# From unit 16: projecting queries and keys ahead of the scores, into two banks in turn

### Which function is being tuned?

```python
def reference(x, W_Q, W_K, W_V, W_O, router_w, router_b, expert_b):
    a = layernorm(x)
    q, k, v = (einsum('bsd,hed->bhse', a, W) for W in (W_Q, W_K, W_V))
    s = where(causal, -1e9, einsum('bhse,bhme->bhsm', q, k) / sqrt(128))
    z = einsum('bhsm,bhme->bhse', softmax(s), v)
    x = x + layernorm(einsum('bhse,hde->bsd', z, W_O))
    p = softmax(x @ router_w.T + router_b)
    top_w, top_i = top_k(p, 8)
    y = x * sum(top_w) + einsum('tk,tkh->th', top_w, expert_b[top_i])
    return x + layernorm(y)
```

### What was edited?

From iteration 16 (`LATER`) TensorE projects the queries and keys of U+2 first and then takes the scores of U+1. From unit 18 the even units are projected into `pT_ps`, the odd ones into `qk_ps`. ACT evicts the projection ahead of the exponentials, DVE inverts the sums of a unit at the head of the next iteration, and both orders are written as a second loop. The steps of the second half are put in other iterations. `pT_ps` no longer holds half of the last batch's output product, so tiles 6 and 7 both wait for all of `o_ps`. The last units are drained in another order. The diff is cut to these parts.

```diff
+LATER = HEADS
 X_TILE_AT = {2 * i - 3: i for i in range(2, TILES)}
-FINISH_FROM = {0: 16, 1: 22, 2: 32, 3: 38, 4: 48, 5: 54}
+FINISH_FROM = {0: 16, 1: 24, 2: 32, 3: 40, 4: 48, 5: 54}
...
-        def o_bank(b, a):
-            return pT_ps[:, 0:D] if b == B - 1 and a == 1 else o_ps[:, a * D:(a + 1) * D]
         def qk_bank(U):
-            return z_ps if U == 1 else qk_ps
+            if U == 1:
+                return z_ps
+            return pT_ps if U > LATER and U % 2 == 0 else qk_ps
...
-            return pT_ps if U < CROSSBAR[0] else qk_ps
+            return pT_ps if U < CROSSBAR[0] else qk_bank(U)
...
         probs_scaled = sem("probs_scaled")
+        last_probs_scaled = sem("last_probs_scaled")
         probs_high = sem("probs_high")
...
                     sp.dma_start(eb_sb[:, :], expert_b).then_inc(small_loaded, 16)
-            stores = {first + 13: e for e, first in FINISH_FROM.items()}
+            stores = {first + 14: e for e, first in FINISH_FROM.items()}
             for U in CROSSBAR:
...
             for e in range(TILES):
-                if FINISH_FROM.get(e, UNITS) + 13 not in CROSSBAR:
+                if FINISH_FROM.get(e, UNITS) + 14 not in CROSSBAR:
                     store(e)
...
-            STEPS = {2: ("attn rstd",), 3: ("residual",), 4: ("mid rstd",), 6: ("mix eps",), 9: ("mix rstd",),
-                     10: ("norm mix",), 11: ("output",)}
+            STEPS = {2: ("attn rstd",), 3: ("residual",), 4: ("mid rstd",), 7: ("mix eps",), 11: ("mix rstd",),
+                     12: ("norm mix",), 13: ("output",)}
...
                     token_rstd(X_TILE_AT[U])
-                for e, step in finish_steps(STEPS, U):
+                for e, step in finish_steps(STEPS, U + 1):
                     finish(e, step)
+            finish(5, "mix rstd")
             finish(6, "attn rstd")
...
             vo_high(5)
-            for U in range(1, UNITS):
+            for U in range(1, LATER):
                 sums_high(U - 2)
-                for e, step in finish_steps(STEPS, U):
-                    finish(e, step)
-                if U == UNITS - 1:
-                    sums_high(U - 1)
                 pT_high(U)
...
                 queries_keys_high(U + 2)
-                for e, step in finish_steps(STEPS_AT_END, U):
-                    finish(e, step)
                 if U - 3 in X_TILE_AT:
...
                 vo_high(U + 5)
-                if U > HEADS and U % HEADS == 1:
+            for U in range(LATER, UNITS):
+                sums_high(U - 2)
+                if U > HEADS and U % HEADS == 2:
                     copy_attention(U // HEADS - 1)
+                for e, step in finish_steps(STEPS, U):
+                    finish(e, step)
+                if U > LATER and U % 2 == 0:
+                    values_high(U // 2)
+                queries_keys_high(U + 2)
+                exponentials(U + 1)
+                pT_high(U)
+                for e, step in finish_steps(STEPS_AT_END, U):
+                    finish(e, step)
+            sums_high(UNITS - 2)
             sums_high(UNITS - 1)
...
-                return attn[:, e, :] if e < TILES - 2 else o_bank(B - 1, e % 2)
+                return attn[:, e, :] if e < TILES - 2 else o_ps[:, e % 2 * D:(e % 2 + 1) * D]
...
                     else:
-                        dve.wait_ge(o_summed, B + e % 2)
+                        dve.wait_ge(o_summed, B)
                     stats("attn", lane, attention(e))
...
-            STEPS = {2: ("attn stats", "attn moments"), 6: ("logits", "negate max"), 7: ("choose", "sum top"),
-                     9: ("mix",)}
-            STEPS_AT_END = {3: ("norm attn",), 4: ("mid stats", "mid moments"), 5: ("norm mid",),
-                            6: ("top", "strike"), 9: ("mix stats", "mix moments")}
+            STEPS = {2: ("attn stats", "attn moments"), 3: ("norm attn",), 4: ("mid stats", "mid moments"),
+                     5: ("norm mid",), 6: ("logits", "negate max"), 7: ("choose", "sum top"), 9: ("mix",),
+                     10: ("mix stats", "mix moments")}
+            STEPS_AT_END = {6: ("top", "strike")}
...
                         nc.vector.tensor_scalar(expos[:, s, P:PCOLS], expos[:, s, P:PCOLS], inv_sum[:, s, 1:2],
-                                                P_SCALE, ALU.mult, ALU.mult).then_inc(probs_scaled, 1)
+                                                P_SCALE, ALU.mult, ALU.mult).then_inc(last_probs_scaled, 1)
...
             later_weights_low(4)
-            for U in range(1, UNITS):
+            for U in range(1, LATER):
                 negate_scores(U + 1)
                 sums_low(U - 2)
-                if U == UNITS - 1:
-                    sums_low(U - 1)
                 pT_low(U)
...
                     values_low(U // 2)
-                for e, step in finish_steps(STEPS, U):
-                    finish(e, step)
                 invert_sums(U + 1)
...
                     centre_router()
+            for U in range(LATER, UNITS):
+                if U > LATER:
+                    invert_sums(U)
+                pT_low(U - 1)
+                sums_low(U - 2)
+                if U == LATER or (U % 2 and U > LATER + 1):
+                    values_low(U // 2)
+                for e, step in finish_steps(STEPS, U):
+                    finish(e, step)
+                negate_scores(U + 1)
+                queries_keys_low(U + 2)
                 for e, step in finish_steps(STEPS_AT_END, U):
                     finish(e, step)
+            pT_low(UNITS - 1)
+            sums_low(UNITS - 2)
+            finish(5, "mix stats")
+            finish(5, "mix moments")
             sums_low(UNITS - 1)
...
                 if not on_crossbar(U):
-                    pe.wait_ge(probs_scaled, U + 1)
-                    if U > 0:
+                    if U < UNITS - 1:
+                        pe.wait_ge(probs_scaled, U + 1)
+                    else:
+                        pe.wait_ge(last_probs_scaled, 1)
+                    if 0 < U < CROSSBAR[0]:
                         pe.wait_ge(pT_split, tensor_count(U) - 1)
...
                     pe.wait_ge(x_split, 2 * (b + 1))
+                    if U == LATER + 2:
+                        pe.wait_ge(pT_split, CROSSBAR[0])
                     for part, base in ((0, QW), (1, KW)):
...
                         for n, (i, j) in enumerate(SPLIT):
-                            first = h == 0 and n == 0 and (a == 0 or b == B - 1)
-                            last = nc.tensor.matmul(o_bank(b, a), z[i][:, s, a * P:(a + 1) * P], w[j][:, h, OW:OW + D],
+                            first = h == 0 and n == 0 and a == 0
+                            last = nc.tensor.matmul(o_ps[:, a * D:(a + 1) * D], z[i][:, s, a * P:(a + 1) * P], w[j][:, h, OW:OW + D],
                                                     start=first, stop=(h == HEADS - 1 and n == 2),
                                                     skip_group_check=True)
-                        if h == HEADS - 1 and (a == 1 or b == B - 1):
+                        if h == HEADS - 1 and a == 1:
                             last.then_inc(o_summed, 1)
...
             for U in range(1, UNITS - 1):
-                scores(U + 1)
-                turn_probs(U)
-                project_qk(U + 2)
-                add_head(U - 2)
+                if U < LATER:
+                    scores(U + 1)
+                    turn_probs(U)
+                    project_qk(U + 2)
+                    add_head(U - 2)
+                else:
+                    project_qk(U + 2)
+                    scores(U + 1)
+                    add_head(U - 2)
+                    turn_probs(U)
                 project_v(U // 2 + 1, U % 2)
...
                 values(U - 1)
+            turn_probs(UNITS - 1)
             add_head(UNITS - 3)
             values(UNITS - 2)
-            turn_probs(UNITS - 1)
             add_head(UNITS - 2)
```

### Where does the old version spend its time?

The page is one execution under the profiler, slowest core; times in us unless marked ns, Lnnn a source line. Parts: engine busy times, 40 slices in busy tenths (PEclk is TensorE's granted clock), DMA queues, the critical chain, the costliest instruction groups (busy, mean ns, idle before and its releaser), DMA issues.

```text
span 285.9 us, 7172 instructions
## 1 busy us (share of the span) xinstructions
PE 269.0 (94%) x2503; PEld 228.9 (80%) x2503; DVE 204.5 (72%) x687; ACT 165.9 (58%) x497; POOL 195.8 (68%) x365
## 2 busy tenths in 40 slices
PE   7979999999999999999999999999999999998661
PEld 7757898898888888788888888888888888886560
DVE  4888999998656767657566766666556685777475
ACT  3876787776556566466455565556555554666220
POOL 4399999962455866797577856897587766883172
PEclk9999999999999999999999999999999999999996
DMA  7994400000022321323212422123232312222001
GB/s 260 398 396 147 150 0 2 0 2 3 0 57 55 58 54 37 53 56 70 60 33 52 78 56 57 38 47 77 55 58 50 70 39 57 55 52 52 2 17 39
DMA packets 42563, 20.35 MB, mean 71 GB/s; under 512 B 38240, under 2 KB 40480, under 8 KB 42528
## 3 DMA queue, kind: packets, MB, share of 16 engines
q1 hardware_dynamic: 42528, 19.90, 27.5%
HBM read 9.60 MB, written 1.05 MB: 37 GB/s over the span
## 4 chain that ended last, share of the span: by engine, by line
PE 76%; POOL 11%; DVE 7%; issue 2%; ACT 2%; POOLq 0%; DVEq 0%
PE qk_ps L864 23%; PE o_ps L918 12%; PE v_ps L882 12%; PE z_ps L900 7%; PE s_ps L843 6%; PE s_ps L840 4%; PE z_ps L904 3%; POOL w_lo L384 2%; POOL expos L394 2%; PE z_ps L935 2%; POOL w_hi L378 2%; PE pT_ps L918 2%; POOL w_raw L376 1%; POOL expos L392 1%; PE aux_ps L828 1%
## 5 line engine op out<-in xcount | busy, mean ns | idle before, releaser
L864 PE MATMUL qk_ps<-xT_hi,w_hi 128*128 128x256 f16 x252 | 61.9, 273 | 0.0
L864 PE MATMUL qk_ps<-xT_lo,w_hi 128*128 128x256 f16 x252 | 61.9, 273 | 0.0
L392 POOL TENSOR_SCALAR expos<-expos,inv_sum 128x128 f32<-128x128 f32 x63 | 24.1, 383 | 52.7 <-DVE inv_sum L722 52.4
L707 DVE SCALAR_TENSOR_TENSOR qk_lo<-qk_ps,qk_hi 128x512 f16<-128x512 f32 x63 | 43.6, 692 | 14.1 <-ACT qk_hi L491 12.2
L482 ACT ACTIVATE expos<-neg_scores,neg_max 128x128 f32<-128x128 f32 x64 | 25.7, 401 | 47.4 <-DVE neg_max L688 45.4
L864 PE MATMUL qk_ps<-xT_hi,w_lo 128*128 128x256 f16 x252 | 48.1, 273 | 0.0
L403 POOL TENSOR_TENSOR probs<-expos,probs 128x384 f16<-128x384 f32 x47 | 43.4, 923 | 4.0
L504 ACT ACTIVATE z_hi<-z_ps 128x256 f16<-128x256 f32 x64 | 24.6, 384 | 33.3 <-PE z_ps L904 33.0
L686 DVE CUSTOM_DVE_ANT_0 neg_scores<-s_ps,mask 128x128 f32<-128x128 f32 x64 | 18.6, 291 | 35.2 <-PE s_ps L843 34.7
L491 ACT ACTIVATE qk_hi<-qk_ps 128x512 f16<-128x512 f32 x63 | 36.3, 576 | 0.6 <-PE qk_ps L864 0.6
L918 PE MATMUL o_ps<-w_hi,z_hi 128*128 128x256 f16 x112 | 31.1, 277 | 3.8 <-DVE z_lo L714 3.8
(11 more groups left out here) (166 smaller groups left out, 727.2 us busy)
## 6 DMA issues: line engine op xcount, KB each, us to landing
w_raw<-in_weights_dram SPq DMA_DIRECT2D x16, 512.0 KB, 5.9
out_dram<-out_sb SPq DMA_DIRECT2D x8, 128.0 KB, 2.0
x_sb<-in_x_dram SPq DMA_DIRECT2D x3, 256.0 KB, 8.2
pT<-probs SPq DMA_TRANSPOSE x47, 2.8
x_sb<-in_x_dram SPq DMA_DIRECT2D x2, 128.0 KB, 2.0
rw_sb<-in_router_w_dram SPq DMA_DIRECT2D x1, 64.0 KB, 9.1
eb_sb<-in_expert_b_dram SPq DMA_DIRECT2D x1, 64.0 KB, 8.9
rb_sb<-in_router_b_dram SPq DMA_DIRECT2D x1, 32.0 KB, 8.9
```

The source lines that it names most:

```text
L392: nc.gpsimd.tensor_scalar(expos[:, s, 0:P], expos[:, s, 0:P], inv_sum[:, s, 0:1], P_SCALE, ALU.mult, ALU.mult)
L707: nc.vector.scalar_tensor_tensor(out=qk_lo[:, U % 2, :], in0=qk_bank(U)[:, :], scalar=QKV_DOWN, in1=qk_hi[:, U % 2, :], op0=ALU.mult, op1= ...
L864: last = nc.tensor.matmul(qk_bank(U)[:, part * SEQ:(part + 1) * SEQ], w[i][:, h, base + c * P:base + (c + 1) * P], xT[j][:, c, b * SEQ:(b ...
```

### What were the times without the change?

| | before |
|---|---|
| time, median of 3 runs (us) | 287.88 (287.77 to 288.1) |
| the profiled execution's own time / its span (us) | 287.71 / 285.9 |
| PE busy (us, share of the span) | 269.0 (94%) |
| DVE busy | 204.5 (72%) |
| ACT busy | 165.9 (58%) |
| POOL busy | 195.8 (68%) |
| chain that ended last | PE 76%, POOL 11%, DVE 7%, issue 2%, ACT 2% |
| granted TensorE clock, mean | 0.99 |

### Faster or slower?

Faster: a run takes 1.6% less time than it did.

| | time, median (us) | ratio to the kernel before, 95% interval |
|---|---|---|
| before | 287.99 (287.77 to 288.4) | |
| with the change | 283.59 (282.75 to 283.82) | 0.984 (0.9817 to 0.9863) |

A forecast was written before the change was run, and what follows sets the result against it. With the ring broken, PE should pace the units: 166.5 us plus 7.4 for the second half, 174 against 180.2, 6.3 less; waits of 1.2 and an end 0.3 longer count against it. Forecast 283.0 us, between 280.2 and 287.0.

The forecast's parts named there:

- a ring: Before the change, scores, negation, exponentials, high part, low part and next scores, not PE's work, pace a unit at 3.80 us.
- a wait of some 0.13 us for the low part: In every unit, PE's scores start just after the low part of queries and keys ends; some 0.13 us is a wait.
- The pace that it gave for PE's own work, 3.62 us: With the change PE paces the units: 3.80 less two waits, about 3.62 us, 166.5 us for 46 units.
- the ring breaks: Projection runs a whole unit ahead of the scores, its eviction no longer behind the exponentials; units go from 3.80 to 3.62 us.
- PE's part of the second half: PE's work for the second half, added to the units' pace: estimated 1.2 us per tile, 7.4 us for six.
- waits, where 1.2 were set: Waits expected in units with much of the second half, with later probabilities and GpSimd the fullest helper: 1.2 us in all.
- the wait that was feared as a loss in most units: Rival: later probabilities arrive after PE wants the values, 0.2 us per unit beyond present pace, about 290 us; slower 0.12.
- 6.3 less 1.2: Units and second half sum to 174 us against 180.2, 6.3 us less; expected waits of 1.2 us count against it.
- The end was set 0.3 us longer: At the kernel's end tile 6 waits for both halves of the output product, 0.3 us more.

### Why was the prediction right?

The main cause of the 4.4 us is the order on ACT: queries and keys are evicted ahead of the exponentials, so the scores of a unit no longer wait for the exponentials of the unit before. That opens a ring (scores, negation, exponentials, high part, low part, next scores) and takes the pace of a light unit, one without steps of the second half, from 3.80 to 3.61 us. With the exponentials put back in front on ACT, and all else of the change kept, the light unit took 3.80 us again and the kernel 298.59 us. The second condition is the new places of the second half's steps: with the old places alone put back, the light unit stayed at 3.61 us, but TensorE waited 6.0 us for the residual from POOL, and the kernel took 291.37 us, slower than before the change. Neither alone gives time: the eviction order alone, on ACT and DVE, took 288.50 us (ratio 1.0013), the new places alone 297.16. What DVE's part of the new order is worth by itself was not taken apart.

Point by point:

- The prediction said that each unit held a wait of some 0.13 us for the low part, hidden in a PE that looks full, and that a ring and not PE's work paced the unit. This held: with the eviction order alone a light unit got 0.14 us shorter (3.66). The pace that it gave for PE's own work, 3.62 us, measured 3.61.
- It said that the ring breaks because the projection runs a unit ahead of the scores and its eviction leaves the place behind the exponentials. Only the second half of this is the cause. With the scores put back ahead of the projection, and one bank, the light unit still took 3.61 us and the kernel 284.17 us. With one bank alone it took 284.77. Both intervals meet that of the changed kernel, so a gain from either, of under 1%, is neither shown nor excluded. The Trainium skill, "Perfetto Trace Analysis", section "Matmuls", advises to rotate independent matmul groups through different PSUM banks so that their eviction overlaps the next group. Here the runs show little need of it: in the changed kernel the low part is done at 141.35 us and the next projection starts at 141.64, so one bank is free in time.
- It gave the new places no term of their own. Here the sum was lucky: it held because the new places were part of the change. With the old places the kernel took 291.37 us, 8.4 more than the forecast of 283.0.
- PE's part of the second half was set at 1.2 us per tile. It measured 1.45: turning 0.22, routing 0.39, turning the choice 0.11, the mix 0.73 (distances of 3.83, 4.00, 3.72 and 4.34 us against 3.61). That is 8.7 us for six tiles, not 7.4. Some 1.4 us are left for waits, where 1.2 were set; 0.8 of them are the values waiting for transposed probabilities, the wait that was feared as a loss in most units and came three times. In all, the stretch from the scores of unit 16 to those of unit 63 gained 4.5 us, where the prediction's terms make 5.1 (6.3 less 1.2).
- The end was set 0.3 us longer, for tile 6 that waits for both halves of the output product. This held: from the last output product's end to the last operation of DVE it is 12.7 us before and 13.1 after. The whole way from the last scores to the end of the span got 0.5 us longer in the profiled execution, but some 0.6 us in it are a fall of the clock, told below. With the scores put back ahead of the projection, one bank and no such fall, that way took 24.8 us, against 24.9 before: the same 13.1 us stand at its end, and the last units were drained in 9.6 us instead of 10.0, which the prediction had not set.

### What carries over to other kernels?

An engine that is busy all the time can still be paced by a ring through other engines: compare the distance from start to start of one repeated instruction with the sum of the back-to-back distances of what lies between. A ring is opened by the one in-order queue on which the link that closes it stands behind a link that it doesn't need; more buffers and an earlier start elsewhere didn't do that here (with both kept and the exponentials put back in front, a light unit took 3.80 us). And an order that makes one product later (the probabilities) moves everything that stands behind it on the same engine: the side work has to be placed anew with it, or it eats the gain.

### What was not expected of the hardware?

The granted clock fell at the end of the changed kernel's profile and not in that of the same kernel with one bank and the scores put back ahead of the projection, although from 256 to 264 us TensorE did the same work in both (busy 3.53 us, then 2.71, of each 4). The last output product, by PE's timeline of the changed kernel and then of the other:

```profile
263.06 0.28 PE L944 MATMUL o_ps<-w_hi,z_hi 128*128 128x256 f16 x1 [0.94 <-DVE z_lo L723]
...
265.32 0.39 PE L944 MATMUL o_ps<-w_hi,z_hi 128*128 128x256 f16 x1 [0.93 <-DVE z_lo L723]
265.51 0.42 PE L944 MATMUL o_ps<-w_lo,z_hi 128*128 128x256 f16 x1
265.72 0.42 PE L944 MATMUL o_ps<-w_hi,z_lo 128*128 128x256 f16 x1
```

```profile
263.07 0.28 PE L944 MATMUL o_ps<-w_hi,z_hi 128*128 128x256 f16 x1 [0.94 <-DVE z_lo L723]
...
265.33 0.28 PE L944 MATMUL o_ps<-w_hi,z_hi 128*128 128x256 f16 x1 [0.94 <-DVE z_lo L723]
265.45 0.27 PE L944 MATMUL o_ps<-w_lo,z_hi 128*128 128x256 f16 x1
265.56 0.27 PE L944 MATMUL o_ps<-w_hi,z_lo 128*128 128x256 f16 x1
```

The matmuls stand 0.21 us apart in the first and 0.11 in the second: 1.2 against 2.4 GHz. From 264 to 268 us the granted clock was 0.67 and 1.00. The six matmuls took 1.25 instead of 0.66 us, so about 0.6 us of that profile's span (281.8 against 281.2 us) is the clock's and not the change's.
